# A four-layer graph network: a wait in the entry's placing, a packed edge product, and whole-chunk products in the last layer

## The edit

Three edits stand in it together.

1. In the entry, before chunk c GpSimd waits until chunk c - 1 has landed; before, it waited for chunk c - 8.
2. In layer 1 the edge features of 4 columns are laid on 4 x 32 = 128 partitions, and the edge weights become a block-diagonal 128 x 384 matrix (zeroed by VectorE, then four loads). One matmul replaces four. The host lays the edge features out accordingly.
3. In the last layer the scaling of the gathered rows and the mixing of a node's own row leave ScalarE. VectorE does each as one product over the whole chunk with a broadcast factor, and the join becomes two products and a sum; the product of the neighbours goes to a new PSUM buffer.

```diff
@@ entry, gpsimd
             for c in range(LATE):
-                if c >= RING:
-                    pool.wait_ge(placed[c % RING], 128 * (c // RING))
+                if c >= 1:
+                    pool.wait_ge(placed[(c - 1) % RING], 128 * ((c - 1) // RING + 1))
@@ layer1
+    PACK = Q // 2
-        we = sb("we", [DE, D])
+        we = sb("we", [PACK * DE, PACK * D])
-        edge = sb("edge", [DE, 2, Q // 2 * 128])
+        edge = sb("edge", [PACK * DE, 2, 128])
-            sp.dma_start(we[:, :], We).then_inc(weights, 16)
+            sp.wait_ge(blank, 1)
+            for i in range(PACK):
+                sp.dma_start(we[i * DE:(i + 1) * DE, i * D:(i + 1) * D], We).then_inc(weights, 16)
-                    sp.dma_start(edge[:, h, :], edge_k[c][:, h * 512:(h + 1) * 512]).then_inc(edge_in[h], 16)
+                    sp.dma_start(edge[:, h, :], edge_k[c, h]).then_inc(edge_in[h], 16)
+            dve.memset(we[:, :], 0.0).then_inc(blank, 1)
-                    for i in range(n):
-                        part = edge[:, at // 4, (at % 4 + i) * 128:(at % 4 + i + 1) * 128]
-                        last = pe.matmul(V(c)[:, a + i, :], part, we[:, :],
-                                         start=first, stop=True, skip_group_check=not first)
-                    last.then_inc(edged, 1)
+                    mine = we[:, at % PACK * D:(at % PACK + n) * D].rearrange("p (q d) -> p q d", q=n)
+                    pe.matmul(V(c)[:, a:a + n, :], edge[:, at // PACK, :], mine,
+                              start=first, stop=True, skip_group_check=not first).then_inc(edged, 1)
@@ layer3, vector: chain
-                dve.wait_ge(scaled, c + 1)
+                n = width(c)
+                dve.wait_ge(exped, c + 1)
+                dve.tensor_tensor(S[:, :, 0:W3], S[:, :, 0:W3],
+                                  ex[:, u, 1, 0:n].unsqueeze(2).to_broadcast([128, n, W3]), ALU.mult)
+                dve.drain()
@@ layer3, vector: join
-                dve.wait_ge(mixed, c + 1)
-                for q in range(n):
-                    last = dve.scalar_tensor_tensor(e_out[:, c % 3, q, :], tile(c)[:, q, 0:D], share[:, u, 0, q:q + 1],
-                                                    e_out[:, c % 3, q, :], ALU.mult, ALU.add)
-                last.then_inc(joined, 1)
+                shared = lambda i: share[:, u, i, 0:n].unsqueeze(2).to_broadcast([128, n, D])
+                mine = e_out[:, c % 3, 0:n, :]
+                dve.drain()
+                dve.tensor_tensor(neighbours[:, 0:n, :], tile(c)[:, :, 0:D], shared(0), ALU.mult)
+                if c >= 3:
+                    dve.wait_ge(normed, c - 2)
+                dve.wait_ge(rows_in[u], 16 * (c // 2 + 1))
+                dve.tensor_tensor(mine, H[:, u, 0:n, 0:D], shared(1), ALU.mult).then_inc(mixed, 1)
+                dve.drain()
+                dve.tensor_tensor(mine, neighbours[:, 0:n, :], mine, ALU.add).then_inc(joined, 1)
@@ layer3, scalar
-                act.drain()
-                for q in range(n):
-                    last = act.activation(tile(c)[:, q, 0:W3], tile(c)[:, q, 0:W3], ACT.Copy,
-                                          scale=ex[:, u, 1, q:q + 1])
-                last.then_inc(scaled, 1)
-            def mix(c):
-                u, n = c % 2, width(c)
-                if c >= 3:
-                    act.wait_ge(normed, c - 2)
-                act.wait_ge(weighed, c + 1)
-                act.wait_ge(rows_in[u], 16 * (c // 2 + 1))
-                for q in range(n):
-                    last = act.activation(e_out[:, c % 3, q, :], H[:, u, q, 0:D], ACT.Copy, scale=share[:, u, 1, q:q + 1])
-                last.then_inc(mixed, 1)
```

More of the change, by code:

```diff
@@ L1218, in layer1 @@
         weights = sem("weights")
+        blank = sem("blank")
         ready = sem("ready")
@@ L1464, in _ @@
         def _(pe):
-            pe.wait_ge(weights, 64 if first else 16)
+            pe.wait_ge(weights, 16 * PACK + 48 if first else 16 * PACK)
             pe.wait_ge(ready, 1)
@@ L1872, in layer3 @@
         psY = ctx.enter_context(nc.psum_tensor("l3_psY", [128, 1024], F32))
-        tanhs = psY[:, :].rearrange("p (q d) -> p q d", q=Q)[:, :, 0:D]
+        psB = ctx.enter_context(nc.psum_tensor("l3_psB", [128, 1024], F32))
+        tanhs, neighbours = (half[:, :].rearrange("p (q d) -> p q d", q=Q)[:, :, 0:D] for half in (psY, psB))
         gathered = Landed(k, "l3", SLOTS)
@@ L1881, in layer3 @@
         scored = sem("scored")
-        scaled = sem("scaled")
         exped = sem("exped")
@@ L2162, in _ @@
                 if t < NL + 1:
-                    mix(t)
                     tanh(t)
@@ L2195 @@
     whole = lambda a: np.concatenate([a, np.zeros((128, NCH * Q - K, DE), np.float32)], axis=1)
-    by_tile = lambda a: whole(a.reshape(128, K, DE)).reshape(128, NCH, Q, -1).transpose(1, 3, 2, 0).reshape(NCH, -1, Q * 128)
+    by_tile = lambda a: whole(a.reshape(128, K, DE)).reshape(128, NCH, 2, Q // 2 * DE).transpose(1, 2, 3, 0)
     dst_ext = np.concatenate([np.full(1, -1, np.int32), dst, np.full(1, NP, np.int32)])
```

## The computation

```python
x = _layernorm(x + gcn(x, src, dst, W, b))                    # layer 0: sums over edges
# layer 1, twice: msg = x[src] @ W_msg + edge_attr @ W_edge; segment_max(msg, dst); + x @ W_root + b
x = _layernorm(x + c2)
# layer 2: softmax-weighted sum of relu(feat[src]) over edges, then @ W
x = _layernorm(x + layer2(x))
# layer 3: attention with a loop edge per node
h = x @ W
e = leaky_relu(a_src[src] + a_dst[dst], 0.2)
e = exp(e - segment_max(e, dst)[dst])
out = segment_sum(h[src] * (e / (denom[dst] + 1e-16))[:, None], dst)
x = _layernorm(x + tanh(out + bias))
```

## The kernel as it stood

| what | value |
|---|---|
| time, median of 3 | 4216.48 us (4209.69 to 4217.98) |
| the profiled execution: its time, its span | 4221.91 us, 4220.1 us |
| GpSimd busy | 2706.1 us, 64% |
| VectorE busy | 2725.3 us, 65% |
| ScalarE busy | 2077.6 us, 49% |
| TensorE matmul busy | 2157.6 us, 51% |
| granted TensorE clock, mean | 0.61 |

### Profiler output for the unedited kernel

One profiled execution on the slowest core, in us unless ns is written; L12 is line 12 of the kernel. 1 busy time (PEld: TensorE's weight loads), 2 busy tenths in 40 slices (PEclk: granted clock), 3 DMA queues, 4 the chain that ended last, 5 costly groups with the idle time before them and its releaser, 6 DMA issues. The chain is left out here.

```text
span 4220.1 us, 43121 instructions
## 1 busy us (share of the span) xinstructions
PE 2157.6 (51%) x9550; PEld 1679.5 (40%) x9550; DVE 2725.3 (65%) x10673; ACT 2077.6 (49%) x4598; POOL 2706.1 (64%) x2760
## 2 busy tenths in 40 slices
PE   5578658777778778855555547777720000000000
PEld 2244117666667777733333337777720000000000
DVE  8899878777745555557777757777744444444444
ACT  8699206665622222234444436656554544544545
POOL 7477766666546666556666556666646666666666
PEclk9899658777755565555555556666655555555555
DMA  1111785555445555445555434444422222222221
GB/s 51 51 40 40 203 254 156 138 138 142 131 143 166 176 165 174 159 131 178 170 170 177 157 111 166 154 159 158 152 75 73 74 66 73 73 66 74 73 66 51
DMA packets 361452, 524.78 MB, mean 124 GB/s; under 512 B 221626, under 2 KB 230607, under 8 KB 360938
## 3 DMA queue, kind: packets, MB, share of 16 engines
q1 hardware_dynamic: 267050, 366.82, 26.0%
q0 software_dynamic: 94144, 155.21, 14.8%
HBM read 230.29 MB, written 291.54 MB: 124 GB/s over the span
## 5 line engine op out<-in xcount | busy, mean ns | idle before, releaser
L2171 PE MATMUL l_psR<-l_diag,l_ones 128*128 128x128 f32 x2 | 0.8, 500 | 1099.0 <-DVE l_diag L2024 1099.0
L1629 POOL DMA_INDIRECT l_G<-t,src x391 | 411.2, 1052 | 230.2 <-issue 104.6
L1307 POOL DMA_INDIRECT l1a_G<-t,src x391 | 376.9, 964 | 260.2 <-DMA l1a_G<-t,src 120.0
L1946 POOL DMA_INDIRECT out<-O,nidx x392 | 385.5, 983 | 231.3 <-issue 107.4
L1307 POOL DMA_INDIRECT l1b_G<-t,src x391 | 380.8, 974 | 236.8 <-issue 104.5
L1929 POOL DMA_INDIRECT l_G<-t,src x391 | 376.4, 963 | 164.7 <-issue 118.6
L2171 PEld LDWEIGHTS l_psR<-l_diag,l_ones 128*128 128x128 f32 x2 | 0.5, 309 | 1099.0 <-DVE l_diag L2024 1099.0
L975 POOL DMA_INDIRECT l_G<-xs,src x327 | 311.0, 951 | 167.4 <-issue 87.8
L642 POOL DMA_INDIRECT O<-x_pad,nidx x344 | 328.0, 954 | 104.8 <-issue 104.8
L207 ACT ACTIVATE O<-O,l_shift,l_rstd 128x96 f32<-128x96 f32 x784 | 291.2, 453 | 27.2 <-DVE l_shift L201 27.2
L1479 PE MATMUL l1b_psE<-l1b_G,ident 128*128 128x384 f32 (+1 forms) x198 | 160.2, 912 | 257.6 <-DMA l1b_G<-t,src 257.6
(11 more groups left out here) (347 smaller groups left out, 6936.4 us busy)
## 6 DMA issues: line engine op xcount, KB each, us to landing
h<-l_G SPq DMA_DIRECT2D x96, 392.0 KB, 2.4
t<-l1b_t_out SPq DMA_DIRECT2D x48, 768.0 KB, 3.7
h<-l_G SPq DMA_DIRECT2D x48, 768.0 KB, 3.8
xs<-en_y SPq DMA_DIRECT2D x48, 392.0 KB, 3.6
t<-l_t_out SPq DMA_DIRECT2D x48, 392.0 KB
l_H<-t SPq DMA_DIRECT2D x48, 392.0 KB, 3.2
en_y<-x_pad SPq DMA_DIRECT2D x48, 384.0 KB, 4.9
t<-l_tr_out SPq DMA_DIRECT2D x48, 384.0 KB
```

The source lines that it names most:

```text
L1307: pool.indirect_dma_start(tile(c)[:, q, :], None, table, bass.IndirectOffsetOnAxis(k.src[:, at:at + 1], 0))\
L1629: pool.indirect_dma_start(tile(c)[:, q, :], None, table, bass.IndirectOffsetOnAxis(k.src[:, at:at + 1], 0))\
L1946: pool.indirect_dma_start(out, bass.IndirectOffsetOnAxis(k.nidx[:, at:at + 1], 0), k.O[:, at, :], None, bounds_check=NP - 1, oob_is_err=Fa ...
```

## On the chip

Change in run time: +1.8%.

The kernel after took 4288.71 us (median of 8 runs, 4286.62 to 4292.09), the kernel before 4213.35 us in the same comparison (8 runs, 4207.79 to 4217.98). The ratio is 1.018, with a 95% interval of 1.0169 to 1.0191: 75 us slower. The profiled execution of after took 4300.73 us (span 4299.0 us), some 12 us above the median of the timed runs; the one of before took 4221.91 us (span 4220.1 us).

What follows compares the result with a forecast made beforehand. The prediction took GpSimd's one-after-the-other issue of row gathers and scatters to set the pace. From 4216.5 us it added 88 for the entry, took off 2 for the edge product and 25 for the last layer: 4278 us, range 4240 to 4305.

Steps and rivals of the forecast that it cites:

- The entry's term: Entry's placing: 42 landing waits at 2.55 us cost 107 us; less 18.6 us of slack, about 88 us slower.
- 18.6 us of slack: GpSimd's idle time between the entry's placing and layer 0's own; taken off the waits, perhaps partly a fixed stage-change cost.
- nothing to win back in the issues: Entry's placing: no return from the wait, as an issue costs 954 ns there against 964 ns in layer 1.
- The last layer's term: Last layer: a chunk about 2.6 us shorter from landing to scatter and a shorter tail, taken as 25 us gain.
- the price of VectorE's products: Last layer: VectorE gains products of some 951 ns a chunk as scaling and mixing leave ScalarE.
- the scatters' 21.7 us of waiting for ScalarE: Last layer: GpSimd's scatters wait 21.7 us for ScalarE's normalized rows; nearly all of that was to go.
- The edge product's term: Layer 1: eight small products become two; worth 2 us of gain, at the layers' ends.
- off the path: Layer 1's edge product: TensorE waits 257.6 us for gathers there, so shortening its work was worth only 2 us.

## Review

### Why the forecast time was right though two of its three terms were not

**The main cause of the measured outcome is the entry's new wait.** GpSimd issues the placing's 344 row gathers back to back; the change makes it stand still after each chunk of 8 until the chunk has landed. With this wait alone put into the kernel before, it took 4297.37 us against 4226.68 us, 71 us more, which is nearly the whole difference of 75 us. The trace of that run shows 42 landing waits of 96.2 us together. With the wait one chunk looser (for the chunk two before), no landing wait was left and the kernel took 4221.38 us against 4221.84 us: the cost is the bare time from an issue to its landing with nothing issued meanwhile.

**The entry's term: right in mechanism, too large.** The forecast took 42 waits at 2.55 us (layer 1's price), 107 us, less 18.6 us of slack: 88 us. Layer 1's 120.0 us are 48 waits by the trace, not 47, so 2.50 us each. The changed kernel showed 93.4 us of waits, 2.22 us each; the price came from a layer whose gathers take 3.1 us (median) to land, and the placing's take 2.5 us. The issue gaps fell by 12.9 us, because each wait swallows a gap of 0.3 us that is paid in any case: 80.5 us net. Of the 18.6 us before layer 0's first issue, 8.2 us stayed, in the changed kernel and with the wait alone; that part was no slack, as the forecast had allowed for, without a number. The entry became 69 us longer. The forecast did say that there was nothing to win back in the issues, and they went from 954 to 950 ns.

**The last layer's term failed in its sign.** The forecast gave 25 us of gain, for a shorter way through each chunk. With this part alone the kernel took 4275.07 us against 4226.68 us: 48 us of loss. The step that failed is the price of VectorE's products: they were priced at VectorE's own time alone, some 951 ns a chunk (which they had), and not at what they do to the engine that sets the pace. The 951 ns came from the row of a product that has one input in PSUM; the new ones have both in SBUF. GpSimd's gather issue went from 963 to 1040 ns and its scatter issue from 983 to 1039 ns, 52.3 us of busy time, and the stage became 51.1 us longer. The products read both inputs, rows and broadcast factors, from SBUF. With the factors in PSUM and the products otherwise alike, the issues fell back to 955 and 985 ns and the kernel took 4221.23 us, 54 us less. That the factors are broadcast is not the reason: a product of layer 1 without any broadcast, shown below, does the same. The Trainium skill bears on this, in "SBUF — State Buffer", section "Who interferes with whom": a VectorE instruction with two SBUF inputs contends with a GpSimd instruction that reads SBUF, one with at most one SBUF input (outside the 2-port modes) does not. These runs agree (1040 ns against 955 ns for the gather). The same section says of an earlier probe that `tensor_tensor` was not seen to stall a DMA; here the issue of the indirect DMAs, which take their row numbers from SBUF, was held up by it, and the measurement decides.

**The gain itself was also mis-read.** Even without that contention the last layer took 1116.7 us against 1121.0 us, 4.3 us less and not 25. The forecast took the scatters' 21.7 us of waiting for ScalarE as time to be had. The waits of the kernel before in the last layer show what it was (total us, times, longest):

```profile
POOL out L1946 <- DMA l_G<-t,src: 102.3, 44, 2.4
...
POOL out L1946 <- ACT O L207: 21.7, 30, 8.8
```

One wait of 8.8 us, and 29 others of (21.7 - 8.8) / 29 = 0.44 us each, of which 0.3 us is the gap between any two issues. The rest is 29 x 0.14 = 4 us. With the factors in PSUM this row was 8.4 us in 4 waits, and the issue gaps had grown from 107.4 to 114.9 us: the gaps had only changed their name.

**The edge product's term was too small.** The forecast gave it 2 us, as TensorE waits there for gathers. Alone it made the kernel 29 us faster (4197.62 us against 4226.68 us), 25 us of that in layer 1's second pass (631.5 to 606.9 us). The step that failed is to call an engine off the path because it waits for the engine that sets the pace, without looking at what its lateness does to that engine's issues and transfers. In the second pass VectorE's chain starts when TensorE has finished, and the chunk's VectorE work and stores follow it. With two products for eight, VectorE's waits for TensorE fell from 106.4 to 83.6 us, GpSimd's issues from 380.8 to 371.3 us and its landing waits from 104.4 to 94.3 us. VectorE's waits before, with the edge product alone, and with the new layout but eight small products (total us, times, longest):

```profile
DVE l1b_G L1341 <- PE l1b_psE L1484: 106.4, 47, 3.2
...
DVE l1b_G L1346 <- PE l1b_psE L1488: 83.6, 47, 3.0
...
DVE l1b_G L1346 <- PE l1b_psE L1490: 101.6, 47, 3.3
```

The shorter issues are the last layer's contention once more, and the kernel before already had it. In the second pass VectorE runs one whole-chunk operation that reads the joined rows twice, both inputs in SBUF and none broadcast (L1376; L1381 with the edge product). In the kernel before a gather often starts beside it:

```profile
2015.03 0.97 DVE L1376 SCALAR_TENSOR_TENSOR l1b_psL<-l1b_R 128x768 f32<-128x768 f32 x1
...
2015.30 1.51 POOL L1307 DMA_INDIRECT l1b_G<-t,src  x1 [2.56 <-DMA l1b_G<-t,src]
...
2016.09 0.95 DVE L1378 TENSOR_TENSOR O<-O,l1b_psL 128x768 f32<-128x768 f32 x1
...
2017.12 0.95 POOL L1307 DMA_INDIRECT l1b_G<-t,src  x1 [0.30 <-issue]
```

With the edge product alone, the operation comes earlier and ends while GpSimd still waits for the landing:

```profile
2047.58 0.97 DVE L1381 SCALAR_TENSOR_TENSOR l1b_psL<-l1b_R 128x768 f32<-128x768 f32 x1
...
2049.44 0.94 POOL L1311 DMA_INDIRECT l1b_G<-t,src  x1 [1.81 <-DMA l1b_G<-t,src]
```

Counted over the trace of before, 35 gathers of that pass start while this operation runs and take 1.24 us on average, against 0.95 us for those that do not meet it: 35 x 0.29 = 10 us. With the edge product alone none starts there, and the issues became 9.5 us shorter.

With the new layout but eight small products, the issues fell too (369.4 us), but the waits did not: the landing waits were 101.9 us, and GpSimd waited another 14.0 us for VectorE's join of an older chunk, 2.8 us before. The second pass took 625.7 us, and 8 us of gain were left in all. So most of the gain comes from the joined product and not from the layout. How an earlier chunk shortens the landing waits (fewer other transfers beside the last gathers, for one) was not taken apart.

**The total** came out within the range, at 4289 us for 4278 us, by luck, since the errors offset one another: the entry was forecast some 18 us too dear, the edge product 27 us too dear, the last layer 73 us too cheap by the run of that part alone. The three parts alone add up to 71 + 48 - 29 = 90 us, the joined kernel lost 75 us; its last layer grew by 39.3 us and not by 51.1 us, with a mean scatter issue of 1014 ns and not 1039 ns. Which issues fall beside a product depends on how the engines stand to one another: 20 scatters started beside one in the joined kernel, 40 with the last layer's part alone. Why they stand better in the joined kernel stays open.

### What to carry to other kernels

Where one engine's issues set the pace, a wait for its own last transfer costs the full landing time of each chunk, and one chunk of distance makes it free: 71 us against nothing here. Price an instruction that is moved to another engine by what it does to the pacing engine beside it, and look where its inputs lie: the same VectorE products cost 48 us with both inputs in SBUF, and nothing with one of them in PSUM. The trace of the kernel before can show such a price, if the row taken for it has its inputs in the same places and not only the same size. Before a wait in a row is counted as a gain, divide it by its number of times and take off the gap that each issue has anyway.

### What the runs showed that was not expected

A single GpSimd issue beside VectorE's products with two SBUF inputs took up to 1.76 us in place of a median of 0.95 us, though it moves no data through VectorE. It ends only after the product has ended: the gather shown above started with 0.70 us of L1376 left and took 1.51 us, and the longest of that pass started with 0.91 us left and took 1.72 us, in both cases 0.81 us beyond the operation's end.

TensorE's granted clock in layer 1's second pass was 0.50 before, the 1.2 GHz level throughout, and 0.64 with the packed edge product alone, with part of the time at 2.4 GHz. With the packed layout and eight small products it was 0.63, nearly the same. Both runs have edge products on 128 rows of the array in place of 32; that this is what moved the clock is not shown. The clock is not what brought the greater part of the time: at 0.63 the pass took 625.7 us, at 0.64 606.9 us.
